# Four orders moved in a four-layer MoE decoder kernel: later weights, products a step apart, rows ahead of weights, an earlier combining

## The chip, the cores and the metric

The kernel runs on one core of a Trainium2 chip. The metric is device time in microseconds (us), from the first to the last instruction and what lies around them. TensorE (PE) multiplies, VectorE (DVE), ScalarE (ACT) and GpSimd (POOL) do the rest, SyncE (SP) issues nearly all transfers.

## The reference

Four layers, each a cross attention and a feed-forward part with experts, over 32 sequences of 64 tokens of 128 numbers (2048 tokens). What matters here is the first two layers:

```python
x = x + tanh(g_xattn[0]) * L0_xattn(norm(x), ctx, ctx)     # decaying sum over time of ctx*ctx, times norm(x)
x = x + tanh(g_ffn[0])   * L0_ffn(norm(x), ...)            # 16 experts, top 2, 64 wide, and a shared one, 352 wide
x = x + tanh(g_xattn[1]) * L1_xattn(norm(x), ctx, ...)     # 16 heads of 8
x = x + tanh(g_ffn[1])   * L1_ffn(norm(x), ...)            # 8 experts, top 2, 512 wide, two layer norms inside
...
```

Layer 1's experts compute, for each token, `y = norm2(relu(norm1(relu(x W1 + b1)) W2 + b2))` for its two experts only in the kernel, and sum the two with their weights. Layers 2 and 3 follow in the same manner; the change does not touch them.

## The kernel before

All is float32. The tokens are four blocks of 512 (`BLOCKS`, four tiles of 128 rows). The program has two blocks of instructions with a border between them, at which every engine waits for the others: `prepare` (line 2512), and all the rest.

`prepare` loads constants, context, rows of block 0, the weights of layer 1's attention (`w_x1`) and of layer 0's experts (`w_l0`), then eleven more transfers of weights (about 7.7 MB, lines 2521 to 2527) and five that clear the sorted rows in DRAM (2.5 MB, line 2532). VectorE opens block 0 there (`open_rows`, line 797: normalise, multiply by the decaying sum, add, normalise again), places the values of layer 1's attention between (`place_values`, line 462) and prepares two biases (lines 2580 to 2583).

Then phase a runs over the four blocks: `ffn0` (line 1059), then the attention of layer 1 (line 486). `ffn0` has 20 steps, (tile, group of four experts or the shared one). In step s TensorE does up(s), down(s-2), turn(s-1) (transposes) and `extras(s)`; ScalarE takes the silu of step s and copies transposes of s-1; GpSimd multiplies the silu with the routing weights; VectorE multiplies it with the up half (`gate_up(s)`, line 1281), and then does its own `extras(s)`. turn(s) waits for gate_up(s), so the chain of the four engines is wound round each step.

From block 1 on, `ffn0` is the merged stage: its extras carry layer 1's routing of the block before (`Routing1`, line 891), and the keys and values of the block's own context. In order: turn the rows (step 3), logits (4), VectorE chooses (4, 5), ranks (TensorE, 6), slots (VectorE, 7 and 8), turn of the context (8), its keys (9), values (10 and 12, placed by VectorE in 10 and 13), GpSimd's scatters of the rows to their slots in DRAM (9 to 16), VectorE's running state (11, 15), transposes of the routing weights (14), the bias product (15, added by VectorE in 16), the wait for it (17). All these products use one PSUM bank (`banks[3]`), hence the order. Every block but the last also carries the opening of the next one: TensorE's sum over time in step 17, VectorE's `opening` in steps 14, 15, 18, 19 and 20. The attention that follows starts with rows that VectorE normalises after this.

`last_routing` (line 1362) routes the last block alone. `experts1` (line 1491) then runs layer 1's experts over 39 chunks of 128 sorted rows, in ten groups of four (the last has three). SyncE loads a chunk's up weights (258 KB, chosen by a register, three buffers; it waits for the relu of the chunk three before), and after the four of group g the rows of group g+1 (two buffers), then it stores group g-3. TensorE does up of group g+1 and down of group g by turns, and turns the rows of group g+2 between; VectorE does both layer norms (`first_moments`, `first_scale`, `second_moments`, `times_gain`), GpSimd the roots, and in groups 5 to 8 gathers the results of block 0's tokens, two transfers in each group. After group 8 (`LAST - 1`) VectorE combines block 0 (`combine_rows`, line 824), which opens phase c (layers 2 and 3 over the four blocks).

Lines of the helpers that the rows name: 301 root, 309 to 326 layer norm, 386 turn of a pair of rows, 391 its copy, 469 placing of values, 667 and 668 the shift of attention's scores, 737 turn of the context, 1127 up, 1151 down, 1140 turn, 1289 and 1292 gate_up, 1347 gated sum of a tile, 1546 up weights, 1528 rows, 1535 store, 1569 turn of rows, 1583 and 1593 up and down of the experts, 1642 relu, 1652 square.

## Time and profile before

| | |
|---|---|
| runs | 1361.35, 1364.57, 1367.69 us |
| median | 1364.57 us |
| profiled execution | 1363.11 us |
| its span, first to last instruction | 1361.3 us |
| TensorE busy | 1152.0 us (85%) |
| VectorE busy | 939.0 us (69%) |
| ScalarE busy | 701.2 us (52%) |
| GpSimd busy | 345.7 us (25%) |
| mean granted clock of TensorE | 0.963 |

The span is what the profile covers. In its rows an engine's idle time stands in brackets with what ended it; a releaser such as PEq or DVEq is a signal of that engine's instruction queue. A clock of 1.00 is 2.4 GHz, 0.50 is 1.2 GHz. Matmuls overlap one another, so two neighbouring rows may overlap too.

### The profile page before, as it was taken

The page shows a single profiled execution, that of the slowest core. Times are in us where ns is not written, and L with a number is a line of the kernel's source. Part 1 is how long each engine was busy: PE and PEld are TensorE (multiplying, and loading weights), DVE is VectorE, ACT ScalarE, POOL GpSimd, SP SyncE. Part 2 cuts the span into 40 slices and gives each one's busy share as a digit, 9 for nine tenths or more (in the row PEclk, how much of TensorE's full clock was granted, in tenths as well). Part 3 has the DMA queues.
Part 4 walks back from the last instruction along what each step waited for, and adds up shares of the span by engine and source line. Part 5 has one row for each costly group of instructions (what it writes and reads, how often), then busy time and mean ns, then how long its engine had stood idle before and what let it go on. Part 6 is the DMA issues. An engine that isn't in the chain of part 4 may idle for free.

```text
span 1361.3 us, 27128 instructions
## 1 busy us (share of the span) xinstructions
PE 1152.0 (85%) x10081; PEld 776.4 (57%) x10081; DVE 939.0 (69%) x2784; ACT 701.2 (52%) x1505; POOL 345.7 (25%) x301
## 2 busy tenths in 40 slices
PE   5987787878878859899799889889889889989887
PEld 3645454455648854456565456566546656546655
DVE  3484665744745677687777787786778686878684
ACT  2543443534456633677445577445576554557542
POOL 2304214123111240163310054300054220045100
PEclk8989798898889989999999999999999999999999
DMA  9200000010035630000100000100000000000000
GB/s 349 74 9 19 14 1 24 1 39 13 2 86 149 160 88 8 0 1 1 28 1 2 0 1 1 35 2 1 1 1 2 15 22 1 9 1 1 2 2 8
DMA packets 35873, 40.09 MB, mean 29 GB/s; under 512 B 4880, under 2 KB 27672, under 8 KB 35356
## 3 DMA queue, kind: packets, MB, share of 16 engines
q1 hardware_dynamic: 33696, 34.15, 8.4%
q0 software_dynamic: 2048, 4.21, 1.2%
q8 instruction: 82, 1.34, 0.4%
q14 instruction: 47, 0.39, 0.1%
HBM read 30.07 MB, written 8.28 MB: 28 GB/s over the span
## 4 chain that ended last, share of the span: by engine, by line
PE 48%; DVE 27%; issue 11%; ACT 6%; POOL 4%; DMA 2%; SPq 0%; DVEq 0%; POOLq 0%; ACTq 0%
PE bank L1993 4%; PE bank L1998 4%; PE bank L1785 4%; PE bank L1127 3%; DVE work L668 3%; DVE small L674 3%; DVE small L667 3%; PE bank L2417 3%; PE bank L2402 2%; DMA q_more<-x_sorted 2%; PE bank L1986 2%; PE bank L517 2%; PE bank L2029 2%; PE bank L525 2%; DVE small L2253 2%
## 5 line engine op out<-in xcount | busy, mean ns | idle before, releaser
L301 POOL TENSOR_TENSOR root<-variance,minus_half 128x2 f32<-128x2 f32 (+1 forms) x68 | 53.8, 792 | 604.1 <-DVE variance L318 345.0
L2168 ACT ACTIVATE work<-work,small 128x128 f32<-128x128 f32 x256 | 78.3, 388 | 84.8 <-DVE small L2295 84.8
L2226 POOL TENSOR_TENSOR small<-small 128x16 f32<-128x16 f32 x32 | 92.9, 2903 | 106.5 <-DVE small L2254 104.9
L1289 DVE TENSOR_TENSOR work<-bank,work 128x256 f32<-128x256 f32 x64 | 27.1, 424 | 90.5 <-POOL work L1251 89.5
L2253 DVE TENSOR_REDUCE small<-work 128x16 f32<-128x1024 f32 x48 | 58.4, 1217 | 42.3 <-ACT work L2132 40.7
L1998 PEld LDWEIGHTS bank<-consts,work 128*128 128x128 f32 x576 | 64.2, 141 | 29.1 <-issue 16.8
L667 DVE TENSOR_REDUCE small<-bank 128x8 f32<-128x512 f32 x96 | 65.7, 684 | 21.3 <-PE bank L525 18.9
L633 ACT ACTIVATE work<-work 128x512 f32<-128x512 f32 x96 | 59.6, 630 | 39.4 <-DVE work L668 38.0
L1998 PE MATMUL bank<-consts,work 128*128 128x128 f32 x576 | 74.9, 275 | 5.2 <-DVE work L2267 2.3
L1151 PEld LDWEIGHTS bank<-w_l,work 128*128 128x128 f32 x352 | 53.9, 202 | 42.4 <-ACT work L1214 22.5
L1993 PE MATMUL bank<-w_x,cxT 128*128 128x512 f32 x128 | 62.0, 605 | 17.1 <-DVE work L2267 17.1
L391 ACT COPY xnT<-bank 128x256 f32<-128x256 f32 x48 | 17.4, 370 | 111.5 <-PE bank L386 111.5
L1207 ACT ACTIVATE work<-bank 128x256 f32<-128x256 f32 (+1 forms) x80 | 31.8, 399 | 82.1 <-PE bank L1127 77.7
L540 PEld LDWEIGHTS bank<-consts,work 128*128 128x128 f32 x384 | 42.8, 146 | 53.2 <-ACT work L633 37.7
L1127 PE MATMUL bank<-w_l,xnT 128*128 128x512 f32 x128 | 72.5, 650 | 0.0
L540 PE MATMUL bank<-consts,work 128*128 128x128 f32 x384 | 59.7, 292 | 14.4 <-ACT work L633 13.1
L1251 POOL TENSOR_TENSOR work<-work,small 128x256 f32<-128x256 f32 x64 | 39.2, 613 | 127.7 <-ACT work L1207 127.6
L640 ACT COPY work<-bank 128x512 f32<-128x512 f32 x96 | 53.8, 586 | 29.0 <-PE bank L540 27.7
L668 DVE TENSOR_TENSOR work<-bank,small 128x512 f32<-128x512 f32 x96 | 66.4, 691 | 3.3
L2417 PEld LDWEIGHTS bank<-w_f,work 128*128 128x128 f32 x512 | 61.0, 192 | 11.9 <-issue 11.9
L2417 PE MATMUL bank<-w_f,work 128*128 128x128 f32 x512 | 62.4, 276 | 1.4 <-DVE xn L2499 1.4
L1986 PE MATMUL bank<-w_x,cxT 128*128 128x512 f32 x128 | 63.2, 615 | 0.0
(342 smaller groups left out, 2885.6 us busy)
## 6 DMA issues: line engine op xcount, KB each, us to landing
work<-in_up_dram SPq DMA_DIRECT2D x39, 258.0 KB, 2.9
y<-work SPq DMA_DIRECT2D x9, 258.0 KB, 4.9
q_more<-x_sorted SPq DMA_DIRECT2D x9, 256.0 KB, 3.5
w_f<-in_f_dram SPq DMA_DIRECT2D x1, 2180.0 KB
w_x<-in_x_dram SPq DMA_DIRECT2D x1, 2115.0 KB
w_l<-in_l_dram SPq DMA_DIRECT2D x1, 2088.5 KB, 9.8
work<-in_ctx_dram SPq DMA_DIRECT2D x8, 256.0 KB, 3.3
w_f1d<-in_f1d_dram SPq DMA_DIRECT2D x4, 512.0 KB
```

The lines of the kernel that those rows point to most:

```text
L540: m = pe.transpose(banks[4 + half][:, (c % 4) * P:(c % 4 + 1) * P], p_sb[t % 2][:, c * P:(c + 1) * P], ident)
L633: act.activation(p_sb[t % 2][:, own], s_sb[t % 2][:, own], ACT.Exp).then_inc(p_ready, 1)
L667: link(dve.tensor_reduce(mx[:, t, hs], s, AX, ALU.max))
L668: ins = dve.tensor_tensor(d, s, mx[:, t, hs].unsqueeze(2).to_broadcast([P, 8, SEQ]), ALU.subtract)
L1127: m = pe.matmul(a[:, :], xt, k_l0["gu"][:, g * 512:(g + 1) * 512], start=True, stop=True)
L1986: pe.matmul(banks[2 + j][:, :], cxT[:, b, :, :], k_x3["wkv"][:, 1024 + 512 * j:1536 + 512 * j], start=True, stop=True).then_inc(v_done, 1)
L1993: pe.matmul(banks[j][:, :], cxT[:, b, :, :], half_of(k_x3["wkv"], j), start=True, stop=True).then_inc(k_done, 1)
L1998: m = pe.transpose(bank[:, (c % 4) * P:(c % 4 + 1) * P], rows[:, c * P:(c + 1) * P], ident)
L2168: ins = act.activation(s_sb[b % 2][:, c * P:(c + 1) * P], s_sb[b % 2][:, c * P:(c + 1) * P], ACT.Exp, bias=negmax[b % 2][:, c:c + 1])
L2226: pool.tensor_tensor(k_rs, k_ssq, half_power, ALU.pow).then_inc(k_rooted, 1)
L2253: link(dve.tensor_reduce(dst, sq.rearrange("p (h d) -> p h d", d=XD), AX, ALU.add))
L2417: m = pe.matmul(y_of(e)[:, t, :], gT[2 * e + c][:, t * P:(t + 1) * P], k_f3["w2"][:, (2 * e + c) * D:(2 * e + c + 1) * D], start=(c == 0), ...
```

## The change

1. The eleven later weights and the five clearing transfers move from `prepare` to the head of SyncE's part in `ffn0` of block 0. The values' placing and the biases of `prepare` move to the head of VectorE's part there (the product they read goes to bank 5).
2. In the merged stage the ranks, the turn of the context, keys, values, the turn of the weights, the bias and the last wait come one step later, the copy of the turned rows one step earlier. The turn of the context waits for the ranks to be read, no longer for the slots. VectorE finds the slots in one piece in step 8. Scatters leave out step 12 and end in 17. In blocks 0 to 2 the sum over time moves from step 17 to 18, and the opening's two pieces of step 18 to step 19.
3. In the experts' stage the rows of group g+1 are issued ahead of the up weights of group g, and the store after them.
4. The gathers run in groups 5 to 7 (three, three, two). `combine_rows` of block 0 is split: its sums after group 7, its statistics inside group 8, its normalisation ahead of group 8's gain. GpSimd gives its root ahead of group 8's second one.

```diff
@@ find_slots
                               dve.tensor_tensor(beyond, ranks, each_tile(held), ALU.is_ge)])
+                dve.sem_inc(self.ranks_read, 1)
@@ ffn0, sync
+                    if i == 0:
+                        load_later_weights(sp)
                     sp.wait_ge(flow_a.opened, due(flow_a.opened, 1))
@@ ffn0, tensor extras
-                            if s == 6:
+                            if s == 7:
                                 routing.rank(pe)
-                            if s == 8:
-                                pe.wait_ge(routing.slots_ready, routing.value())
+                            if s == 9:
+                                pe.wait_ge(routing.ranks_read, routing.value())
                                 context_a.turn(pe, banks[3])
-                            if s == 9:
+                            if s == 10:
                                 context_a.keys(pe, banks[3])
-                            if s in (10, 12):
+                            if s in (11, 13):
                                 pe.wait_ge(kv1.k_ready, due(kv1.k_ready, 1))
-                                if s == 12:
+                                if s == 13:
                                     pe.wait_ge(kv1.v_ready, due(kv1.v_ready, 2))
-                                kv1.values(pe, (s - 10) // 2, banks[3])
-                            if s == 14:
+                                kv1.values(pe, (s - 11) // 2, banks[3])
+                            if s == 15:
                                 pe.wait_ge(kv1.v_ready, due(kv1.v_ready, TILES))
                                 routing.turn_comb(pe)
-                            if s == 15:
+                            if s == 16:
                                 routing.bias(pe)
-                            if s == 17:
+                            if s == 18:
                                 pe.wait_ge(routing.route_done, routing.value())
-                        if s == 17 and more:
+                        if s == 18 and more:
                             sum_over_time(pe, banks[3])
@@ ffn0, scalar extras
-                            if s == 4:
+                            if s == 3:
                                 routing.take(act)
@@ ffn0, gpsimd
-                        if routing is not None and 9 <= s <= 16:
-                            routing.scatter(pool, s - 9)
+                        if routing is not None and 9 <= s <= 17 and s != 12:
+                            routing.scatter(pool, s - 9 - (s > 12))
@@ ffn0, vector
                     link(dve.memset(h_shared[:, :, 352:384], 0.0))
+                    if i == 0:
+                        place_first_values(dve, link)
...
-                            if s in (7, 8):
-                                some(slots, 1)
+                            if s == 8:
+                                run(slots)
...
-                            if s == 10:
+                            if s == 11:
                                 for t in (0, 1):
                                     kv1.place_values(dve, t, banks[3])
-                            if s in (11, 15):
+                            if s in (12, 16):
                                 some(state, 1)
...
-                            if s == 16:
+                            if s == 17:
                                 routing.add_bias(dve)
...
-                        if s == 18:
-                            some(opening, 2)
                         if s == 19:
-                            some(opening, 3)
+                            some(opening, 5)
@@ experts1, sync
                     for g, tiles in enumerate(GROUPS):
+                        if g >= 1:
+                            load_rows(g + 1)
                         numbers = expert_numbers(mybir.EngineType.SP, g)
...
-                        if g >= 1:
-                            load_rows(g + 1)
                         if g >= 3:
                             store(g - 3)
@@ experts1, gpsimd
-                        if g in (5, 6, 7, 8):
-                            for k in range(2):
-                                find_row(pool, 0, 2 * (g - 5) + k)
+                        if g in (5, 6, 7):
+                            for row in range(3 * (g - 5), min(3 * (g - 4), 2 * TILES)):
+                                find_row(pool, 0, row)
+                        if g == LAST - 1:
+                            give_root(pool, 4)
                         pool.wait_ge(second_variance, since_routing(second_variance, g + 1))
                         pool.tensor_tensor(r2[:, 0:n], v2[:, 0:n], minus_half[:, 0:n], ALU.pow).then_inc(second_root, 1)
-                        if g == LAST - 1:
-                            give_root(pool, 4)
@@ experts1, vector
+                    combining = combine_rows(dve, link, 0)
+
                     def rest_of(g, numbers):
                         first_scale(g, numbers)
+                        if g == LAST - 1:
+                            some(combining, 3)
                         second_moments(g)
+                        if g == LAST - 1:
+                            run(combining)
                         times_gain(g, numbers)
+                        if g == LAST - 2:
+                            some(combining, 3)
...
                         rest_of(g, numbers)
-                        if g == LAST - 1:
-                            run(combine_rows(dve, link, 0))
@@ prepare, vector
                 opening = open_rows(dve, link, 0, banks[2])
-                some(opening, 9)
-                for t in range(TILES):
-                    kv1.place_values(dve, t, banks[3 + t // 2])
                 run(opening)
-                dve.wait_ge(bias_done, 1)
-                link(dve.tensor_tensor(bo1[:, :], banks[0][:, 0:D], k_x1["bo"], ALU.add))
-                dve.tensor_scalar(bo1[:, :], bo1[:, :], tg[:, 1:2], None, ALU.mult)
-                dve.tensor_scalar(scaled[:, 0:1], k_x1["bq"], HD ** -0.5, None, ALU.mult)
```

`load_later_weights(sp)` holds the sixteen transfers in their old order (without their wait for GpSimd's clearing of the source), `place_first_values(dve, link)` the seven removed lines of VectorE's part.

## Rows read from the trace of the kernel before

**Rows 1.** The page of the profile, first line.

```profile
span 1361.3 us, 27128 instructions
```

**Rows 2.** Timeline, first 48 us: start, duration, engine, line; in brackets the idle time before.

```profile
14.74 1.01 POOL L301 TENSOR_TENSOR root<-variance,minus_half 128x4 f32<-128x4 f32 x1 [4.27 <-DVE variance L318]
...
17.06 1.11 DVE L326 TENSOR_SCALAR xn_next<-x_all,norm_small,root 128x128 f32<-128x128 f32 x4
...
19.63 2.33 SPq L2532 DMA_DIRECT2D x_sorted<-y_rows  x5
...
22.37 1.28 ACT L372 ACT_TABLE_LOAD   x1 [8.66 <-PEq L2587]
```

**Rows 3.** Busy time by stretch: TensorE, loads, VectorE, ScalarE, GpSimd; clock, DMA share, GB/s.

```profile
22.40:31.70 9.30, 8.24 (x23) 5.77 (x24) 3.85 (x26) 3.04 (x7) 0.00 (x0) 0.50 1.02 430
...
40.00:42.00 2.00, 2.00 (x12) 1.20 (x10) 0.42 (x1) 1.07 (x3) 1.09 (x2) 1.00 0.32 94
```

**Rows 4.** TensorE's waits, 101 to 157 us (first merged stage): total, times, longest.

```profile
PE bank L737 <- DVE token_slots L984: 3.3, 1, 3.3
...
PE bank L1027 <- DVE v_blocks L469: 2.7, 1, 2.7
...
PE bank L453 <- ACT work L459: 1.1, 1, 1.1
...
PE bank L930 <- ACT qT L924: 1.0, 1, 1.0
...
PE bank L1037 <- ACT small L1032: 1.0, 1, 1.0
...
PE bank L954 <- DVEq L949: 1.0, 1, 1.0
...
PE bank L437 <- ACT cT L742: 0.9, 1, 0.9
...
PE bank L1140 <- DVE work L1289: 0.7, 1, 0.7
```

**Rows 5.** Busy time by stretch, merged stage; last, line 1127 alone (TensorE, loads) in block 0.

```profile
120.00:138.70 18.70, 13.29 (x87) 8.80 (x86) 10.70 (x37) 8.07 (x18) 11.32 (x13) 0.97 0.12 37
...
138.70:147.70 9.00, 7.96 (x31) 5.32 (x30) 4.33 (x18) 3.08 (x7) 4.35 (x5) 0.69 0.03 8
...
33.60:50.40 16.80, 11.26 (x22) 3.26 (x22) 1.00 0.43 160
```

**Rows 6.** Timeline of the merged stage, VectorE.

```profile
114.65 0.16 DVE L969 TENSOR_SCALAR dispatch<-bank 128x8 f32<-128x8 f32 x1
...
118.29 0.17 DVE L984 CAST token_slots<-small 128x8 uint32<-128x8 f32 x1
...
134.61 2.21 DVE L326 TENSOR_SCALAR last_rows<-x_all,norm_small,root 128x128 f32<-128x128 f32 x2
...
158.19 0.35 DVE L1347 SCALAR_TENSOR_TENSOR x_all<-bank,tg,x_all 128x128 f32<-128x128 f32 x1
```

**Rows 7.** Experts: TensorE's wait; the chain; SyncE's timeline; transfers issued at 431.0.

```profile
PE bank L1569 <- DMA q_more<-x_sorted: 10.6, 9, 1.6
...
435.12 1.91 ACT work L1652
...
437.03 1.04 ACT work L1642 x4
...
438.60 3.48 DMA q_more<-x_sorted
...
445.39 1.91 ACT work L1652
...
441.13 7.71 SPq L1546 DMA_DIRECT2D work<-in_up_dram  x4
...
work<-in_up_dram SPq DMA_DIRECT2D x1, 258.0 KB, 3.9
```

**Rows 8.** Timeline, end of the experts' stage, VectorE.

```profile
508.68 1.12 DVE L326 TENSOR_SCALAR xn_next<-x_all,norm_small,root 128x128 f32<-128x128 f32 x4 [1.12 <-POOL root L301]
```

More of the change, by code:

```diff
@@ L2555, in _ @@
                 context_a.keys(pe, banks[3])
[L2556 removed]
+                pe.matmul(banks[5][:, 0:D], k_x1["bv"].to_broadcast([P, P]), k_x1["wo"],
                           start=True, stop=True).then_inc(bias_done, 1)
@@ L2575, in _, with load_later_weights, place_first_values @@
                 opening = open_rows(dve, link, 0, banks[2])
[L2576 to L2578 removed]
                 run(opening)
[L2580 to L2583 removed]
+        def load_later_weights(sp):
+            for name, dst in (("f1", w_f1[:, :]), ("f1b", w_f1b[:, :])):
+                sp.dma_start(dst, args[name]).then_inc(weights_loaded, 16)
+            for c in range(4):
+                sp.dma_start(w_f1d[:, :, c, 0:D], args["f1d"][:, c, :, :]).then_inc(weights_loaded, 16)
+            for name, dst in (("a3", w_a3[:, :]), ("x2", w_x2[:, :]), ("f2", w_f2[:, :]), ("x3", w_x3[:, :]),
+                              ("f3", w_f3[:, :])):
+                sp.dma_start(dst, args[name]).then_inc(weights_loaded, 16)
+            by_partition = x1_dram.rearrange("(p n) d -> p (n d)", p=P)
+            for at in range(0, CHUNKS1, 8):
+                own = slice(at * D, min(at + 8, CHUNKS1) * D)
+                sp.dma_start(by_partition[:, own], y_rows[:, 0:own.stop - own.start]).then_inc(cleared, 16)
+        def place_first_values(dve, link):
+            for t in range(TILES):
+                kv1.place_values(dve, t, banks[3 + t // 2])
+            dve.wait_ge(bias_done, 1)
+            link(dve.tensor_tensor(bo1[:, :], banks[5][:, 0:D], k_x1["bo"], ALU.add))
+            dve.tensor_scalar(bo1[:, :], bo1[:, :], tg[:, 1:2], None, ALU.mult)
+            dve.tensor_scalar(scaled[:, 0:1], k_x1["bq"], HD ** -0.5, None, ALU.mult)
         WEIGHTS = 11
         prepared = named("first_loaded set_up act_done bias_done", "b")
+        bias_done = prepared[3]
         with nc.Block() as block:
```

17 lines of the change are left out of this document (2 added, 15 removed).

## The prediction

> **What bounds the kernel now.** I read the page first. The span is 1361.3 us [rows 1]; the profiled execution took 1363.11, so 1.8 us lie outside it, and the median of the runs, 1364.57, is 1.5 above that execution. The stages follow one another on the same tensors and PSUM banks, so time saved inside one stage is saved at the end, unless the next stage's start hangs on another engine. So I took the four places that the diff touches and asked of each which wait ends last.
>
> The start. The second block of the program begins at 22.37 us, when ScalarE stops waiting for the block's end [rows 2]. VectorE's last normalised rows were ready at 17.06 + 1.11 = 18.17, GpSimd was done by then, but SyncE issued its last transfer from 19.63 to 21.96: SyncE's list of weights holds the other engines. TensorE idles, its granted clock falls to 1.2 GHz, and all of 22.4 to 31.7 runs at 0.50 [rows 3].
>
> The merged stage (layer 0's experts with the previous block's routing; three of the four blocks). TensorE's waits in the first of them [rows 4]: 3.3 us for the slots, 2.7 for the placed values, and six of 0.7 to 1.1, each because TensorE asks for something in the very step in which another engine makes it. They sum to 11.7 us. The other two stages have the same list, but with 1.3 instead of 2.7 in the last. Behind the longest pair the clock falls as well: 0.69 over 9.0 us [rows 5]. At 0.69, 62% of that time was at half speed; of 7.96 us of busy TensorE half of this, 2.5 us, is the loss. A step without extras takes 16.80 / 11 = 1.53 us (two matmuls of that line each) [rows 5].
>
> Layer 1's experts. TensorE waits nine times, 10.6 us in all, for the sorted rows of a group [rows 7]. The chain that ended last runs in each group through the square, the relu, the transfer of rows (issued 438.60, 3.48 us) and back to the next square, 435.12 to 445.39: 10.3 us a group.
>
> The end of that stage. VectorE alone works: groups, then the combining of the first block, in which it waits 1.12 us for a root [rows 8].
>
> **The change part by part.**
>
> Late weights. SyncE's eleven weight transfers and five clearing ones leave the first program block; its last issue there is then that of layer 0's weights. VectorE's placing of values goes behind the border too, so the normalisation starts when its root is there, 14.74 + 1.01 = 15.75 [rows 2], and ends at 16.9 (1.11 more). The border cost 22.37 - 21.96 = 0.4, so the second block starts at 17.3: **-5.0 us**. The moved placing and biases (some 2.7 us, an estimate: the normalisation began 1.3 late because of half of them) lie beside the transposes, the table load and the router products; were that cover gone, they would cost all of it. The clock: if the shorter idle no longer lets it fall, half of the 8.2 us busy at 0.50 would be an upper bound of 4.1; much of it is hidden behind VectorE's routing, and I put the recoverable part at 2.5, the lower end at 0. In the merged stage it fell behind waits of 0.7 and 2.7 us, and stood at 0.97 in the stretch with those of about 1 us [rows 4, 5]; here idles of about 1.2 and 1.4 us (an estimate) lie close together, between the two. I take the middle, **-1.3**.
>
> Merged stage. Rank, context, keys, values, combination and bias come a step later than what they wait for, the first copy by ScalarE a step earlier, and the context waits for the ranks only. All 11.7 us can go. What is late next is VectorE's gating multiply. (a) Choosing now delays the transposes of step 6 instead of the ranks: 0.5 stays of 1.0. (b) The slots take VectorE from 114.65 to 118.46, 3.8 us with another step's multiply and add inside, 3.3 without [rows 6]. They stand in one piece now. A step leaves VectorE some 1.1 us (1.53 less a multiply), so the next multiply is 2.2 late; TensorE fills 0.6 of it with the context: 1.6 stays. (c) Steps 12 to 16 get the first part of the state, a normalisation, two placings and the opening of the next block in a row. From 120.0 to 138.7 GpSimd is busy 11.3 us and VectorE 10.7 [rows 5]; without its 5.4 us of waits TensorE would want that stretch in 13.3, and both must pass work to each other in it. I keep 2.9 of waiting. (d) The wait for the added bias, one step later like the bias, 0.4. In all 5.4 us stay. GpSimd's eight scatters skip step 12 and end in step 17; the stage ends two steps on, which hides their landing. Net waits -6.3. For the clock I take most of 2.5 back, and a little for each restart: **-9.0 per stage, -27 for three**. The ends: -13 (nothing in the waits' place, full clock) and -5 (only waits, the clock still falls).
>
> Here row and rule meet: two normalising instructions of VectorE took 2.21 us beside GpSimd's square [rows 6], where four of the same size took 1.11 [rows 2]. The Trainium skill (SBUF — State Buffer, Who interferes with whom) says that the two engines share a port pair as an exclusive lock, so that one stands still for the other's whole instruction. By that rule, and the row agrees, closer steps bring more of these collisions, and (c) would be 4 rather than 2.9.
>
> Opening of the next block. Its product and sum move from step 18 to 19, in three blocks (0 to 2). The gating multiply of step 19 no longer waits for them, but all that VectorE does afterwards, root and normalisation, comes later: 1.5 us of work moves behind a multiply that gains 0.4. The attention that follows starts with VectorE's gated sum at 158.19 and its next normalisation [rows 6], so this is on the path: **+1.1 each, +3.3**. Bounds 0 and 1.5.
>
> Experts. A group's rows are issued a whole group earlier, so the 10.6 us of waits can go. SyncE's list has the same length, so the first up weights of a group still leave 3.06 us after the relu (438.07 to 441.13) and land 3.9 later, as those of the group before [rows 7]. A product of 0.9 and a relu of 1.04 follow: 3.06 + 3.9 + 0.1 + 0.9 + 0.1 + 1.04 = 9.1 us instead of 10.3. Seven such periods would give 8.4; other groups wait less than this one (the mean is 10.6 / 9 = 1.2, of which 0.2 to 0.3 stays), so I take 1.0 each: **-7**. Bounds: -10.6, and -3 if transfers that follow a store land later still.
>
> Combining. It runs inside the last groups, so VectorE works through its own root wait (1.12) and the root of the group: **-1.4**; TensorE's side would gain 3, but VectorE starts the attention. Bounds 0, where the gathered rows land late (three gathers in a group leave GpSimd no slack), and -3.
>
> Sum: -5.0 - 1.3 - 27 + 3.3 - 7 - 1.4 = -38.4. On the profiled execution 1324.7, on the median 1326.
>
> **Rivals.**
>
> A, the merged stage keeps its time: GpSimd and VectorE are its bound. For it: 11.3 and 10.7 busy us of 13.3. Against: that stretch is a third of the stage, and in the rest TensorE's waits were for a copy, a rank and the slots. Each stage then gives 4, not 9: -23, 1341.
>
> B, up weights fully bind the experts at the old pace. For it: 3.9 us of landing behind a store, on which rows no longer wait with it. Against: nothing lengthens the list. -3 instead of -7: 1330.
>
> C, everything is hidden, or a new wait of the same size stands in each stage (transfers for block 1 late: they are wanted after step 14, about 50.4 - 6 + 3 = 47, and would land about 46.5, since the transfers that ran dry at about 40.5 [rows 3] now start 6 us later): within 0.5%, about 1362. Only many of these together do it.
>
> D, slower. The clock. Fewer long waits but many short ones, and TensorE stays at 1.2 GHz through the merged stages. Each 9.0 us at 0.69 costs 2.5; at 0.50 the 40 us of a stage would cost some 16, three of them 48, against -38: 1374. It decides once more than 38 us of work are lost, that is nearly all of all three stages. Against: the stretch from 120 to 138.7 holds four waits of 0.7 to 2.7 us and stands at 0.97 [rows 4, 5]. The Trainium skill (TensorE: Matmul & The Clock Gate, A second HAM failure mode: psum-queue depth-cycling) says that frequent short idles between groups of matmuls make the clock swing between its levels and pay the cost at each swing. By that rule the swings would come in every merged stage; the trace agrees only behind the last of those four waits.
>
> **Numbers.** Forecast (-38) 0.72, B 0.08, A 0.14, C 0.03, D 0.03. The forecast's own bounds, not all at one end, are 1311 to 1337. The range 1311 to 1345 holds these, B and A. 0.5% (6.8 us) is about what a measurement here can tell from no change. Faster by over 0.5%: 0.72 + 0.08 + 0.14 = 0.94; within 0.03; slower 0.03.
>
> **What would show it.** The second block starts at 17.3 us, clock 1.00 up to 31; TensorE's waits for slots and placed values are gone and new ones for the gating multiply sum to about 5 us a stage; the stage is 9 us shorter; no wait for sorted rows, one of some 0.4 us for up weights, groups of 9.1 us; the attention after a merged stage starts 1.1 us later relative to TensorE's last product. Wrong if the clock in the merged stages is under 0.9, if a wait for block 1's rows shows near 47 us, or if VectorE waits for gathered rows near the end of the experts.

## The result and the profile after

The changed kernel takes 1333.22 us (median of 4 runs, 1331.07 to 1336.15) against 1365.71 for the kernel before (4 runs, the three shown and one more): ratio 0.9766, 95% interval 0.9739 to 0.9793, or 32.5 us less. The profiled execution has a span of 1331.9 us against 1361.3 [rows 1], 29.4 less.

To see where the 29.4 us come from, I cut both traces at the same products of TensorE: its first transposes in each stage, which are the marks of the timeline. Stage by stage, in us:

| stretch, from first transpose to first transpose | before | after | change | forecast |
|---|---|---|---|---|
| start to the second block | 22.40 | 18.39 | -4.0 | -5.0 |
| block 0 of layer 0's experts (nothing merged) | 45.23 | 48.93 | +3.7 | -1.3 |
| attentions of blocks 0, 1, 2 behind it | 25.25, 25.29, 25.24 | 26.05, 26.34, 25.68 | +2.3 | +3.3 |
| merged stages of blocks 1, 2, 3 | 63.45, 63.59, 62.10 | 56.41, 54.57, 49.56 | -28.6 | -27 |
| last attention, experts, combining | 177.45 | 171.92 | -5.5 | -8.4 |
| second phase | 851.30 | 854.05 | +2.8 | 0 |
| sum | | | -29.4 | -38.4 |

A second profiled execution of each kernel (experiments 9 and 10), cut in the same way, gives -5.7, +4.0, +3.4, -30.1, -12.5 and +2.3, in sum -38.6. So one pair of executions fixes the merged stages to some 2 us, and the experts only to some 7.

**The start.** Timelines of SyncE's queue and of VectorE after (start, duration, engine, line; in brackets the idle time before and who ended it):

```profile
18.35 0.33 SPq L2577 DMA_DIRECT2D w_f<-in_f_dram  x1
...
29.91 3.25 SPq L2586 DMA_DIRECT2D x_sorted<-y_rows  x5
33.21 0.46 SPq L763 DMA_DIRECT2D work<-in_x_dram  x1
```

```profile
16.85 1.12 DVE L326 TENSOR_SCALAR xn_next<-x_all,norm_small,root 128x128 f32<-128x128 f32 x4 [1.13 <-POOL root L301]
...
18.59 1.67 DVE L469 TENSOR_TENSOR v_blocks<-bank,consts 128x128 f32<-128x128 f32 x8
...
52.04 0.87 DVE L309 BATCH_NORM_STATS2 bn_small<-work 128x6 f32<-128x128 f32 x4 [4.12 <-DMA work<-in_x_dram]
```

The normalisation ends at 17.97 instead of 18.17 [rows 2], and the second block follows at once. The placing of values, 18.59 on, is hidden, as forecast. But the rows of block 1 are issued at 33.21, behind ten megabytes of weights and clearing transfers, and VectorE waits for them until 52. TensorE's timeline shows what that costs:

```profile
56.23 0.69 PE L1143 MATMUL bank<-consts,work 128*128 128x128 f32 x2 [5.97 <-DVE work L1294]
56.72 1.91 PE L1130 MATMUL bank<-w_l,xnT 128*128 128x512 f32 x2
```

The second line is the same pair of products that takes 1.02 us at full clock: behind the wait the clock is half. Busy time by stretch (length; TensorE, its weight loads, VectorE, ScalarE, GpSimd, granted clock, DMA share, GB/s):

```profile
18.40:27.00 8.60, 6.20 (x33) 4.25 (x34) 6.66 (x38) 3.87 (x9) 0.10 (x1) 1.00 0.83 231
27.00:52.00 25.00, 22.54 (x121) 15.34 (x118) 7.52 (x22) 13.56 (x33) 7.94 (x13) 1.00 0.96 362
52.00:62.00 10.00, 5.76 (x19) 3.82 (x20) 4.40 (x17) 2.95 (x7) 4.21 (x6) 0.66 0.00 1
```

In 18.4 to 52.0 the DMA engines move 8.6 x 231 + 25 x 362 = 11.0 MB, and then nothing: the rows land with the last of it. The kernel before, where SyncE began to issue the late weights at 3.71, moved 395 GB/s from 18.35 to its end of traffic at 40.5; here it is 328 from 18.35 to 52.0, after five microseconds (13.0 to 18.35) in which nothing moved.

**The merged stage.** TensorE's waits in it, block 1 (who waited for whom, us in total, times, longest). The reader should set them against [rows 4]: the waits for the slots, the placed values, the choice and ScalarE's four copies are gone, and most of what is left waits for the gating multiply (lines 1294 and 1297); 2.0 us of such waits stood in this stage before too, 1.3 of them ahead of the stretch of [rows 4].

```profile
PE bank L1143 <- DVE work L1294: 3.3, 4, 1.4
PE bank L1143 <- DVE work L1297: 1.8, 1, 1.8
PE bank L1154 <- ACT work L1217: 1.0, 2, 0.6
```

Behind the 1.8 us and the 1.2 that follows it the clock falls once more. Busy time by stretch: this fall; the merged stage of block 1 in the kernel before; and the three merged stages after:

```profile
138.20:142.20 4.00, 4.00 (x15) 2.74 (x15) 2.69 (x8) 1.38 (x3) 2.10 (x4) 0.60 0.10 33
```

```profile
92.88:156.33 63.45, 48.72 (x263) 33.21 (x263) 34.45 (x147) 24.43 (x57) 22.37 (x29) 0.95 0.04 13
```

```profile
93.37:149.78 56.41, 49.69 (x263) 34.53 (x264) 34.24 (x143) 24.51 (x57) 22.06 (x28) 0.91 0.05 15
...
176.12:230.69 54.57, 46.63 (x262) 32.25 (x263) 34.58 (x143) 24.45 (x57) 21.89 (x28) 0.97 0.05 15
...
256.37:305.93 49.56, 45.61 (x260) 31.97 (x261) 27.84 (x123) 24.45 (x57) 19.56 (x26) 0.97 0.11 35
```

Block 3 opens no next block: VectorE is busy 27.84 us there instead of 34, and that stage gained most. TensorE's work is the same, but in block 1 the clock is lower than before, 0.91 against 0.95.

**The attention behind it.** TensorE's timeline, second pair of rows, and the stretch after it, where the clock stands at 0.79:

```profile
73.20 0.41 PE L386 MATMUL bank<-consts,last_rows 128*128 128x128 f32 x2 [2.53 <-DVEq L337]
```

```profile
72.00:80.00 8.00, 6.10 (x31) 2.59 (x32) 5.93 (x11) 3.48 (x7) 0.36 (x1) 0.79 0.04 11
```

The same wait in the kernel before:

```profile
72.44 0.41 PE L386 MATMUL bank<-consts,last_rows 128*128 128x128 f32 x2 [1.45 <-DVEq L337]
```

So the opening's later place costs 1.1 us of waiting, as forecast.

**The experts.** TensorE's waits, 365 to 480 us:

```profile
PE bank L1586 <- DMA work<-in_up_dram: 6.0, 7, 2.0
PE bank L386 <- DVEq L838: 4.6, 1, 4.6
PE bank L1604 <- DVE work L1693: 3.8, 1, 3.8
```

The waits for sorted rows [rows 7] are gone but for one of 0.5 us; waits for up weights stand in for more than half of them (6.0 us here, 6.0 to 9.3 in the six executions with this order). The longest, on SyncE's queue and TensorE:

```profile
400.00 0.33 SPq L1551 DMA_DIRECT2D work<-in_up_dram  x1
400.38 0.43 SPq L1538 DMA_DIRECT2D y<-work  x1
400.86 0.51 SPq L1531 DMA_DIRECT2D q_more<-x_sorted  x1
403.40 7.54 SPq L1551 DMA_DIRECT2D work<-in_up_dram  x4
```

```profile
407.88 1.38 PE L1586 MATMUL bank<-qT,work 128*128 128x128 f32 x8 [2.01 <-DMA work<-in_up_dram]
```

Store, rows and then 2.0 us of register loads (401.37 to 403.40) stand ahead of the group's first weight, which lands 4.35 us after its issue (chain of waits: 403.40 to 407.75). TensorE was ready at 405.87.

The register loads became longer by the change. The kernel before needs 1.5 us for them in this place (from 439.59, the end of the store, to 441.13 [rows 7]): its first one takes 0.30 us in every group but the very first (0.50). In the changed kernel the first one takes 0.80 to 1.03 us in the five groups in which it stands behind a store and the rows, in that order, and 0.30 to 0.32 in the four in which it follows only one of the two. In the other five executions with this order it takes 0.74 to 1.00 us in the same five groups; in none of the four with rows behind the weights does it take more than 0.31 there. Why the first load takes longer there is open.

### The profile page after: what moved, and what is told of

It reads as the page before. It is cut to its first block, busy times and chain, and to the rows that moved or that the text cites. A ratio compares the mean times of both kernels' runs of the same rounds, so it can differ in the third digit from the quotient of the medians.

```text
span 1331.9 us, 27129 instructions
## 1 busy us (share of the span) xinstructions
PE 1149.9 (86%) x10081; PEld 778.2 (58%) x10081; DVE 939.6 (71%) x2784; ACT 703.0 (53%) x1505; POOL 345.5 (26%) x301
## 4 chain that ended last, share of the span: by engine, by line
PE 47%; DVE 27%; issue 10%; ACT 5%; POOL 4%; DMA 3%; SPq 2%; DVEq 0%; POOLq 0%; ACTq 0%
PE bank L2002 5%; PE bank L2007 4%; PE bank L1794 4%; DVE work L668 3%; DVE small L667 3%; DVE small L674 3%; PE bank L2426 3%; PE bank L2411 2%; PE bank L1995 2%; PE bank L517 2%; PE bank L2038 2%; PE bank L525 2%; DVE small L2262 2%; PE bank L1130 2%; PE bank L1586 2%
## 5 line engine op out<-in xcount | busy, mean ns | idle before, releaser
L540 PEld LDWEIGHTS bank<-consts,work 128*128 128x128 f32 x384 | 42.1, 144 | 54.0 <-ACT work L633 38.4
L2470 ACT ACTIVATE work<-bank 128x512 f32<-128x512 f32 x64 | 37.0, 600 | 49.2 <-PE bank L2411 47.5
```

The lines of the kernel that those rows point to most:

```text
L540: m = pe.transpose(banks[4 + half][:, (c % 4) * P:(c % 4 + 1) * P], p_sb[t % 2][:, c * P:(c + 1) * P], ident)
```

## Experiments

All are timed in turn with the kernel before on the same chip, so what compares between them is the ratio to it (changed kernel: 0.9766, and 0.9745, interval 0.9716 to 0.9774, in a second comparison). Executions of one kernel lie up to 13 us apart, and the traces differ mostly in where TensorE's clock falls; so the traces, cut at the same marks, decide where the ratios are close.

**1. Rows first.** SyncE's part of layer 0's stage:

```diff
-                    if i == 0:
-                        load_later_weights(sp)
                     sp.wait_ge(flow_a.opened, due(flow_a.opened, 1))
...
                         load_context(sp, context_a, i + 1)
+                        if i == 0:
+                            load_later_weights(sp)
```

> The changed kernel (1333.2 us, ratio 0.9766) with the rows and the context of block 1 issued ahead of the late weights instead of behind them. Theory L (the rows are late because SyncE issues them at 33.2 us behind ten megabytes of weights, and lie behind them in the queue): the waits of 4.1 us on VectorE and 6.0 us on TensorE near 52 us go, block 0's last TensorE product before the attention comes at about 61.5 us instead of 67.3, and the time is 1327.5 (1326 to 1329). Rival M (the late weights hurt by the traffic itself, wherever they stand, or what the rows gain is lost to the later weights): no more than 1 us, 1332 to 1334.

Measured: 1326.06 us, ratio 0.9714 (0.969 to 0.9738). TensorE's waits from 20 to 60 us no longer have the 6.0:

```profile
PE bank L1143 <- DVE work L1294: 2.3, 2, 1.5
PE bank L1119 <- ACT xnT L391: 1.5, 1, 1.5
```

Block 0's stage ends (first transpose of the attention) at 60.87 us instead of 67.32. Theory L holds: six microseconds were lost to the place of small transfers (rows and context), the first of which is issued 15 us earlier here (18.33). Of the six, 4.4 are TensorE's wait (1.5 instead of 6.0); the rest is the half clock behind it. The later weights had no one waiting for them.

**2. Late weights back in the first block.**

```diff
                 sp.dma_start(w_l0[:, :], args["l0"]).then_inc(l0_loaded, 16)
+                load_later_weights(sp, set_up)
```

(and the wait for set_up ahead of the clearing transfers, as before).

> The changed kernel with the late weights and the clearing transfers back in the first program block; VectorE's placing of values stays behind it. Theory L: the second block starts at about 22.3 us instead of 18.4 (+4.0), the clock at the start is half again (+2.5), but block 1's rows land in time (-6): net 0 to +1, 1333 to 1334.5; the moving of the weights brought nothing in sum. Rival M (the rows were late by the traffic, not by their place behind the weights): the start is lost and the wait near 52 us stays: 1338 to 1340.

Measured: 1331.63 us, ratio 0.9758 (0.9729 to 0.9787), the changed kernel's to within what can be told. The second block starts at 23.80, the clock is 0.50 in 24 to 32 us, no wait for rows stands near 50 us, and the stage ends at 68.48 instead of 67.32. So the moving of the late weights, as it was made, brought 1 us by the end of this stage, and nothing that can be told by the time: what the start gave, the rows took.

**3. The opening in step 18.**

```diff
+                        if s == 18:
+                            some(opening, 2)
                         if s == 19:
-                            some(opening, 5)
+                            some(opening, 3)
```

> The changed kernel with the product and the sum of the next block's opening back in VectorE's step 18; TensorE's sum over time stays in its step 18. Theory O (each attention that follows begins 1.1 us later because of the move): the wait of TensorE for VectorE's queue before the second pair of rows falls from 2.5 to about 1.5 us in blocks 0 to 2, and the time by 3.3 to 1330 (1329 to 1331.5). Rival P (VectorE now stands in step 18 for the sum over time, which TensorE makes a step later, and the gating multiply of step 19 is late by as much): the waits only change their place, 1333 to 1334.

Measured: 1323.37 us, ratio 0.9701 (0.9676 to 0.9725): 8.9 us less than the changed kernel, not 3.3. TensorE's timeline and the stretch after it, which answer to 73.20 and 72 to 80 above:

```profile
71.38 0.41 PE L386 MATMUL bank<-consts,last_rows 128*128 128x128 f32 x2 [1.07 <-DVEq L337]
```

```profile
70.00:78.00 8.00, 5.90 (x40) 2.59 (x36) 7.12 (x12) 4.80 (x9) 0.54 (x1) 1.00 0.06 19
```

The wait is 1.07 instead of 2.53 us, and the clock stays at 1.00. The three attentions take 23.18, 23.53 and 23.25 us instead of 26.05, 26.34 and 25.68: 8.1 us less, 4.4 of it waits (3 x 1.46), the rest, 3.7, the clock. The merged stages keep their length (56.44, 54.55), so rival P falls: VectorE does not stand there for the sum over time. Theory O holds in kind, but its price left the clock out. It had also the wait too long: 1.07 us, where 1.5 was expected.

**4. Numbers ahead of their weights.** SyncE's list in the experts:

```diff
-                        numbers = expert_numbers(mybir.EngineType.SP, g)
...
                             sp.dma_start(w_up[n % 3], ...)
+                            number = number_of(n + 1)
...
+                        if g >= 1 and t == 1:
+                            load_rows(g + 1)
```

> The changed kernel with SyncE's loads of expert numbers taken one by one right after the previous weight's issue, the rows in the gap behind a group's second weight, the store where it was. Theory N (up weights wait because SyncE issues the first of each group 3 us late, behind rows, store and five register loads): the seven waits of 6.0 us and the two half-clock stretches go, all groups take 8.5 us, the last sum of squares but one comes 9 us earlier, and the time falls to 1324.5 (1323 to 1327). Rival T (the weights wait because their transfers take 4 us beside rows and store): the waits stay near 5 us, 1331 to 1333. Rival V (VectorE's own work in the last groups binds instead): TensorE gains but the stage's end moves by less than 5 us, 1328 to 1331.

Measured: 1327.38 us, ratio 0.9722 (0.9691 to 0.9753). TensorE's waits, 364 to 470 us:

```profile
PE bank L1592 <- DMA work<-in_up_dram: 1.8, 3, 0.8
```

From the second turned group of rows of the stage to the last one TensorE takes 70.35 us (374.62 to 444.97), where the six executions with the order of the changed kernel (listed in experiment 5) take 73.4 to 77.1, in the mean 75.5; experiments 8 and 11, which hold the same edit, take 69.8 and 71.3. Of rival T (4 us of transfer beside rows and store) the landing time is true: it was 4.3 to 4.6 us behind a store here as well; but with the issue earlier it hardly shows. Theory N holds, but with 5 to 6 us (5.0 by these means, 6.0 by the ratios) rather than 9; the time, 1327.4, lies just above its range. Here SyncE loads one number at a time, in 0.26 to 0.28 us but for two (0.47 and 0.53).

**5. Rows behind the weights again.** Experts as before, all else as changed.

```diff
                     for g, tiles in enumerate(GROUPS):
-                        if g >= 1:
-                            load_rows(g + 1)
                         numbers = expert_numbers(mybir.EngineType.SP, g)
...
+                        if g >= 1:
+                            load_rows(g + 1)
                         if g >= 3:
```

> The changed kernel with the sorted rows of the experts issued behind a group's weights again. Theory N (rows ahead removed TensorE's waits for rows, but the up weights, issued 3 us late in each group, took most of their place): TensorE waits some 10 us for rows again and not for weights, the groups take 10.2 us each, the last sum of squares comes 2 to 3 us later, and the time is 1335.5 (1334.5 to 1337). Rival W (the order was worth the 7 us of the forecast): 1339 to 1341. Rival Z (worth nothing): 1333.

Measured: 1336.86 us, ratio 0.9783 (0.9763 to 0.9803). The interval overlaps those of the changed kernel, so the time alone decides nothing. The traces do: from the first turned group to the last, the four executions with rows behind the weights (the two of before, this one, and experiment 7) take 88.7, 91.9, 89.6 and 88.3 us, and the six with rows ahead and nothing else changed in that stage's groups (the two of the changed kernel, experiments 1, 2, 3 and 6) 85.4, 82.8, 85.0, 86.0, 82.7 and 86.0. The means are 89.6 and 84.7: the order is worth 4.9 us. TensorE's waits, 365 to 510 us:

```profile
PE bank L1572 <- DMA q_more<-x_sorted: 11.5, 9, 2.3
```

For up weights it waited 1.5 us here, in two waits. Between theory N (2.3 us) and rival W (7) the truth lies in the middle.

**6. Combining at the end.**

```diff
                         first_scale(g, numbers)
-                        if g == LAST - 1:
-                            some(combining, 3)
                         second_moments(g)
...
                         rest_of(g, numbers)
+                        if g == LAST - 1:
+                            run(combining)
```

(with the gathers two a group in four groups and the fourth root behind the second one, as before).

> The changed kernel with the first block's combining in one piece after the last group but one, the gathers two a group in four groups, and the fourth root behind the second one, as before. Theory D (the combining inside the groups is worth 4 us, as the traces have it between the last sum of squares but one and the next stage's first product): the first product of the next attention comes 4 us later, 1337 (1336 to 1338.5). Rival F (the forecast's 1.4): 1334 to 1335.

Measured: 1335.06 us, ratio 0.9761 (0.9737 to 0.9785), between the ranges of theory D and rival F, which by itself shows nothing. The trace does: from the last turned group of rows to the second phase's first transpose it takes 27.92 us, 26.97 in both profiles of before and 26.98 in experiment 7; with the combining inside the groups 24.38, 23.88, 23.75, 23.74, 23.86 and 23.81. So the split is worth 3 to 4 us, theory D. TensorE's waits for VectorE in this run, which in the changed kernel are 4.6 and 3.8 (above):

```profile
PE bank L386 <- DVEq L838: 10.0, 1, 10.0
PE bank L1604 <- DVE work L1693: 0.4, 1, 0.4
```

**7. The shift alone.** The kernel before, with the steps of TensorE, ScalarE, GpSimd and VectorE in the merged stage as changed, and the opening in step 18.

```diff
-                            if s == 6:
+                            if s == 7:
                                 routing.rank(pe)
...
-                                pe.wait_ge(routing.slots_ready, routing.value())
+                                pe.wait_ge(routing.ranks_read, routing.value())
```

> The kernel before with the shift of the merged stage's extra products alone (TensorE's, ScalarE's, GpSimd's and VectorE's steps, the wait for the ranks in place of that for the slots); the opening's product and sum stay in VectorE's step 18, everything else as before. Theory S (stages shorter by 8.9, 8.9 and 12.7 us, and the shorter idle before the second pair of rows keeps TensorE's clock up in each following attention, 1.4 us apiece as in the run with the opening at 18): -30.5 - 1 - 4 = -35, 1330 (1327 to 1333). Rival H (part of the stages' gain hung on the earlier start, which moved the clock): 1337 to 1342. Rival A of the prediction (4 us a stage): 1350.

Measured: 1335.73 us, ratio 0.978 (0.9761 to 0.9798). The merged stages take 56.42, 54.50 and 49.34 us, those of the changed kernel to 0.2 us: 28.9 less than before, and they need nothing of the rest of the change. The attentions take 23.20, 23.84 and 23.65, 5.1 less. Up to the second phase this kernel is 35 us ahead of the one before, as expected; the time is 30 us less, outside theory S's range, because the second phase takes 3 us more (826.0 against 822.6 from its later mark), here as in the changed kernel. Rivals H and A fall by the lengths of the stages.

**8. Three repairs together.** The edits of experiments 1, 3 and 4.

> The changed kernel with the three edits together: rows and context ahead of the late weights, the opening's product and sum in step 18, the experts' numbers loaded one by one ahead of their weights. If the three are independent (their single gains against the changed kernel, by the ratios to the kernel before, 0.0052, 0.0075 and 0.0044, sum to 0.017): ratio 0.9595, 1309 (1305 to 1314). Rival: two of them share a gain (the clock after the earlier start): 1315 to 1320.

Measured: 1318.09 us, ratio 0.9644 (0.9626 to 0.9663), 0.012 below the changed kernel (0.010 by its second comparison). The expectation of 0.017 took 0.0075 for experiment 3, whose ratio gives 0.0065; the sum is 0.016, and the ratio would be 0.9605. In this execution the clock fell at the second block's start (0.51 in 20 to 24 us), and after the first transposes of the attention, though the wait there was 1.07 us as in experiment 3:

```profile
67.00:75.00 8.00, 6.86 (x36) 3.03 (x36) 6.43 (x10) 4.59 (x9) 0.00 (x0) 0.79 0.00 0
```

The waits are those of the single repairs; what is missing against them lies where the clock fell: 2.2 us in block 0's stage against experiment 1, and 2.4 in the three attentions against experiment 3. That is one execution, and the second phase, too, was 1.2 us longer than in the changed kernel.

**9. Before again, 10. Changed again.**

> The kernel before, profiled a second time, for one question: from the first product of the second phase (538.7 us in the first profile) to the end the changed kernel takes 825.7 us and the kernel before took 822.6, though nothing is changed there. Theory X (the granted clock differs from execution to execution, and the first profile of before had fewer falls): this stretch comes out at 824 to 827. Rival Y (something of the change carries over, such as the transfers of the gathered rows): it is 822 to 823 again. The time itself: ratio 1.000.

> The changed kernel, profiled a second time: which of its clock falls come again. Theory X: the fall behind the wait for block 1's rows (52 to 60 us), the one behind VectorE's queue (73 to 80 us) and those at the end of the merged stages of blocks 1 and 2 come again, since an idle of over 1 us stands ahead of each; the start of the second block and the second phase may differ by 1 to 3 us. Rival Y: all lie where they lay, to 0.3 us. The time: ratio 0.976.

Before again: 1364.81 us, ratio 0.9984 (0.9962 to 1.0005), second phase from the same mark 822.7 us: theory X fails for it. Changed again: 1331.53 us, ratio 0.9745; 825.7 us there. The falls at 52 us (0.64, 0.51), behind the opening (0.70) and at the end of block 2's merged stage (0.50) come again. The one at the end of block 1's does not: behind the same two waits, 1.77 and 1.17 us, the clock stays at 1.00, so there theory X fails. The merged stages take 53.6, 55.9 and 49.4 us here, and 63.3, 63.6 and 62.1 in before again. The start differs (0.80 in 20 to 24 us, 1.00 the first time). In the second phase most stretches between the marks agree to 0.1 us in all kernels; the differences lie in one kind of 21.7 us, which takes 22.8 in some executions, and in those of 90 us, which take 89.9 to 93.4. In that of the second phase's second block both executions of before took 89.93, the changed kernel 93.13 and 91.27. The waits in its first 30 us are the same in the two changed executions (3.4, 1.2 and 0.4 us as the longest groups), and in one the clock fell and in the other it did not.

**11. The square a step later.** GpSimd, on top of experiment 8:

```diff
-                        if more and s == 13:
+                        if more and s == 14:
                             square_context(pool)
```

> The kernel with the three repairs (ratio 0.9644), and GpSimd's square of the context issued in step 14 instead of 13, behind a scatter, so that it no longer runs beside VectorE's two normalising instructions (2.21 us beside it, 1.1 alone). Theory Q (the collision makes the gating multiply of step 14 late): TensorE's wait for it falls from 1.8 to about 0.7 us in each of blocks 1 and 2, the clock no longer falls behind it, and the stages shorten by 1 to 3 us each, ratio 0.9625 (0.9605 to 0.964). Rival R (the square now delays the root of the next block's opening by as much, or collides with the placing of values instead): the wait only moves to steps 15 to 16, ratio 0.964 to 0.9655.

Measured: 1311.81 us, ratio 0.9585 (0.9558 to 0.9613), the fastest here: 1.6% below the changed kernel in the same comparison (0.9745). It is 8 us below experiment 8 by the ratios, but these stem from two comparisons, between which the changed kernel's own ratio moved by 0.002, or 3 us; by the spans, 1311.0 and 1316.3, it is 5. VectorE's timeline, first of experiment 8, then of this one:

```profile
124.17 2.21 DVE L326 TENSOR_SCALAR last_rows<-x_all,norm_small,root 128x128 f32<-128x128 f32 x2
```

```profile
122.38 0.80 DVE L326 TENSOR_SCALAR last_rows<-x_all,norm_small,root 128x128 f32<-128x128 f32 x2
```

GpSimd's timeline, in the same order; its square (line 775) ran beside those two instructions, and now runs behind them:

```profile
124.98 1.05 POOL L775 TENSOR_TENSOR work<-work 128x512 f32<-128x512 f32 x1
```

```profile
124.45 1.05 POOL L775 TENSOR_TENSOR work<-work 128x512 f32<-128x512 f32 x1
```

The time of 0.80 is that of the pair of instructions without the square; the 1.1 of the expectation is the 1.11 of [rows 2], which are four of them. TensorE's wait for the gating multiply of that step, in the same order:

```profile
127.96 0.55 PE L1143 MATMUL bank<-consts,work 128*128 128x128 f32 x3 [1.77 <-DVE work L1297]
```

```profile
124.75 0.55 PE L1143 MATMUL bank<-consts,work 128*128 128x128 f32 x3 [0.36 <-DVE work L1297]
```

So theory Q has the wait right: 1.4 us go in block 1, and the wait does not move to the steps behind it (the next one is 1.15 instead of 1.17). The rest is not shown to be the square's. The two merged stages take 54.98 and 53.45 us instead of 56.39 and 54.53, but in experiments 1 and 2, with the square in its old place, they took 54.60 and 53.25, and 53.51 and 53.24. The three attentions take 18.76, 18.78 and 18.78 us from their second pair of rows on instead of 20.19, 19.43 and 19.36, but 18.75, 19.07 and 18.79 in experiment 3. The ratio lies below theory Q's range. The clock still falls for some 5 us in the first merged stage (0.77 in 128.5 to 133.0), behind the wait of 1.15. VectorE's four normalising instructions there, which run beside a scatter and a gating multiply of GpSimd, still take 1.82 us instead of the 1.11 of [rows 2]:

```profile
128.28 1.82 DVE L326 TENSOR_SCALAR xn_next<-work,norm_small,root 128x128 f32<-128x128 f32 x4
```

## Why the prediction was right, and which of its steps missed

The sign and the range were right: 1333.2 lies in 1311 to 1345, 7 us above the forecast of 1326. Of its six terms the merged stage's and the opening's were right in size, or near it; the late weights' was right too, but a consequence of that edit stood unpriced beside it; the experts' was too large, the combining's too small by half; and the clock's share came only in some executions. That the total came within 7 us is in part luck: the rows' landing took 6 us that no term had, and the merged stages and the combining gave 3 to 6 more than forecast.

**Merged stage, -9.0 each: right.** -7.0, -9.0 and -12.5, in sum -28.6 against -27 (28.5 to 31.2 in the ten executions with the shift and the square in its old place), and experiment 7 shows that they stand alone. What is late next was named rightly: the gating multiply, with 5.1 us of waits in block 1's stage (3.3 and 1.8), against 5.4 forecast in all. The single terms came as well: for (a) 0.33 us against 0.5, for (b) 1.42 and 0.39 against 1.6, for (c) 1.77 and 1.17, in sum 2.94, against 2.9; only (d), 0.4, did not show. What the mean hides: block 3, without an opening, gave 12.5, and block 1 only 7.0, where TensorE's clock stood near half for some 6 us at its start; in the second execution block 1 gave 9.8. Term (c) was put down to VectorE and GpSimd both full. Experiment 11 shows that 1.4 us of it were one collision, that of the square with the normalisation, which the prediction saw at its 2.21 us [rows 6] but took as a price of closeness instead of one of order: the same collision, and the same 2.21, stand in the kernel before. The rule of the Trainium skill (SBUF — State Buffer, Who interferes with whom), that the two engines lock each other out for whole instructions, fits in the main: 2.21 beside the square, 0.80 without, and the first of the two instructions ends at 126.12, just behind the square's end at 126.03 (single records of experiment 8's trace). But it began at 124.17, 0.8 us ahead of the square's start, and alone it takes 0.34; what held it until the square began is open.

**Late weights, -5.0: right by itself, and wrong in its price.** The profiled pair gives -4.0, the second pair -5.7. The root of the normalisation came at 14.74 in the first execution of before and at 15.80 in the changed kernel, but at 16.01 in the second of before; so this differs from execution to execution, and not by the edit. Over all executions the second block starts at 22.4 to 24.2 us with the late weights ahead of it (four, mean 23.6) and at 17.8 to 19.4 without (nine, mean 18.5). The failed sentence is in rival C: the rows "would land about 46.5, since the transfers that ran dry at about 40.5 now start 6 us later". Six microseconds later is right for the bytes: up to 18.35 the changed kernel had moved 2.2 MB less, at 395 GB/s 5.7 us. But they also moved more slowly, 328 GB/s instead of 395, which is the other half of the delay; why was not separated. They ended at 52, and experiments 1 and 2 show that this took back all that the start gave. The prediction had the mechanism and the time when the rows are wanted (47), gave it a margin of half a microsecond and then put no price on it in the sum. The Trainium skill (DMA: Bandwidth & Descriptors, Queues, rings and completion order) says that on each DMA engine descriptors are consumed in the order of the ring. The trace agrees, since the rows landed when the traffic ended.

**The clock at the start, -1.3: right in kind.** In the profiled execution it did not fall before 52 us, in the second one it was 0.80 in 20 to 24 us. Block 0's stage took 45.2 and 44.0 us before; without the wait for rows it took 42.5 in experiment 1, but 44.7 and 43.2 in experiments 8 and 11, where the clock fell again at its start.

**Opening, +1.1 each: right in its wait, too small in its effect.** 2.53 and 2.56 us instead of 1.45 to 1.49. Against before, the attentions grew by 2.3 in all (3.4 in the second pair, 3.3 forecast), since the clock fell there in the kernel before as well. But the comparison that mattered for an engineer is with the shift and without this move: 8.1 us (experiment 3). Of these the prediction had 3.3. It missed 1.1 of waits, since without the move the shift shortens them below the old 1.45, and 3.7 of clock, as it never asked what a shorter wait would do to it.

**Experts, -7: too large.** -3.3 in the profiled pair, -4.9 in the mean of ten executions. The step that failed is the period of 9.1 us: from the third turned group on the groups took 8.5 to 12.6, in the mean 9.8, since the wait for the first up weight, put at 0.2 to 0.4, was up to 2.0, and twice the clock fell behind it. It is rival B's mechanism: at its full price in the profiled pair, half way to it in the mean. Two inputs of the period were too small. "SyncE's list has the same length" was not so: from the relu to the issue it took 3.55 us (399.85 to 403.40) instead of 3.06, since the first register load had become 0.5 longer. And the landing, taken as 3.9 us from a row of the kernel before, was 4.35 behind store and rows. Experiment 4 shows the cure. In the kernel before 1.5 us of register loads had stood in the list, covered by the wait for rows.

**Combining, -1.4: too small.** 3 us, TensorE's side of the bound, which the prediction had named: VectorE's tail did not bind as much as it thought.

**The second phase, 0: +2.8, and open.** Nothing is changed there, and the difference lies in a few stretches between the marks, and where these were looked at, in clock falls. Two executions of before and eleven of kernels with the shift came out on two sides (822.6 and 822.7; 824.5 to 827.1), which is more order than chance alone would give. Whether a stage's clock depends on where in time the stage begins was not separated from other causes.

Rivals A and D did not come: the shift gained more than twice rival A's 4 us a stage, and the clock was 0.91 to 0.97 in the merged stages. The rule of the Trainium skill (TensorE: Matmul & The Clock Gate, A second HAM failure mode: psum-queue depth-cycling) on frequent short idles, which spoke for D, is in part borne out: falls do come in the new stages, behind waits of 1.2 to 1.8 us near the end and behind several of 0.5 to 0.7 at the start, but one or two of 4 to 8 us a stage, as in the kernel before, and not a stage at 1.2 GHz.

## What to carry to other kernels

When a block of transfers is moved, list every small transfer that now stands behind it on the same queue and ask when it is wanted; put the small ones first. Look for what else a removed wait had covered: here SyncE's own register loads, 1.5 us a group, which in the new order became 2. And price a wait on TensorE by its length and the clock behind it: shortening one by 1.5 us gave 2.7 in the mean of three places.

## What the runs showed of the hardware

Equal waits do not have equal clocks behind them. Behind the 2.5 us in block 0's attention the clock fell in every profile with that wait. Behind waits of 1.07 to 1.1 us in the same place the attentions lost 0 to 0.3 us in experiment 3 and 0.6 to 1.4 in experiment 8, against the 18.76 of experiment 11, which has the same waits. In block 1's merged stage the clock fell to 0.50 behind waits of 1.77 and 1.17 us in the first execution of the changed kernel and stayed at 1.00 behind the same two in the second. And two executions of one and the same program differed by 7.0 us in span (1331.9 and 1324.9).

Four issues of SyncE (line 2579, from 19.15 us) took 6.92 us, where the five weights of line 2582 took 0.4 to 1.6 each: in such a list the issuing itself holds up what stands behind, beside the ten megabytes ahead of it.

The first register load of a group on SyncE took 0.30 us where rows and then the store had been issued ahead of it, and 0.74 to 1.03 us where the store and then the rows had been.
